# x_i gathered straight into the held rows of a graph layer, with the second bias added elsewhere

### What is the reference?

```python
# x: 50000 x 256; src, dst: 25000 edges, sorted by dst; W1: 512 x 512, W2: 512 x 256
x_i, x_j = x[dst], x[src]
feat = concatenate([x_i, x_j - x_i], axis=-1)
msg = relu(feat @ W1 + b1) @ W2 + b2
agg = segment_sum(msg, dst, 50000) / (deg + 1e-8)
out = layernorm(x + agg)          # rows without an edge: layernorm(x)
```

### Which lines change?

x_i is gathered into its slot of `hold`, and the separate buffer `xi` is gone; `hold` grows from 21 to 23 slots. For groups below 20 GpSimd adds b2 to the held row in place, once the group's x_i has been transposed. For the groups from 20 on, ScalarE adds b2 to layer 2's PSUM banks in place, and VectorE's addition is gone. A gather waits for the scatters of the group that held its slot. In step 20 GpSimd issues its gathers, the last block's row and the wait for the stored blocks in another order. The broadcast of b2 moves from ScalarE's to SyncE's queue.

```diff
@@ -40,7 +40,7 @@
 SLOTS = 5
 ACT_ROWS = 3
 FILL_STEPS = 20
-HOLD = FILL_STEPS + 1
+HOLD = FILL_STEPS + 3
 ROWS_WITH_GATHERS = 168
 AHEAD = 3
 FIRST_BLOCKS = 7
@@ -117,7 +117,6 @@
         w2_raw = hold[:, HOLD - 3].rearrange("p t f -> p (t f)").rearrange("p (c n) -> p c n", c=HC)
         tail = hold[0:TAIL, HOLD - 7]
 
-        xi = sb("xi", [P, 2, TILES, FEAT], F32)
         xj = sb("xj", [P, 2, TILES, FEAT], F32)
         xt_hi = sb("xt_hi", [P, 2, KC, GROUP], F32R)
         xt_lo = sb("xt_lo", [P, 2, KC, GROUP], F32R)
@@ -130,6 +129,7 @@
 
         ident = sb("ident", [P, P], F32)
         b2_row = sb("b2_row", [P, FEAT], F32)
+        b2_col = sb("b2_col", [P, MC], F32)
         b1_col = sb("b1_col", [P, HC], F32)
         eps = sb("eps", [P, 1], F32)
         ends_same = sb("ends_same", [1, EROWS], F32)
@@ -174,7 +174,8 @@
         scattered = [sem(f"scattered{slot}") for slot in range(HOLD)]
         xt_turned = sem("xt_turned")
         xt_hi_done, xt_lo_done = sem("xt_hi_done"), sem("xt_lo_done")
-        residual = sem("residual")
+        residual, biased = sem("residual"), sem("biased")
+        b2_wide = sem("b2_wide")
         l1_done, l2_done = sem("l1_done"), sem("l2_done")
         h_done, h_lo_done = sem("h_done"), sem("h_lo_done")
         summed = sem("summed")
@@ -284,6 +285,7 @@
             sp.dma_start(tail, x[BLOCKS * BLOCK:NODES, :].rearrange("(p r) f -> p r f", p=TAIL)).then_inc(tail_in, 16)
             sp.wait_ge(same_ready, 1)
             sp.dma_start(same_dram.rearrange("(q e) -> q e", e=EROW), same_bf[:, :]).then_inc(same_out, 16)
+            sp.dma_start(b2_row[:, :], b2.partition_broadcast(P)).then_inc(b2_wide, 16)
             for blk in ahead_blocks():
                 b = blk[0] + SLOTS - 1
                 store_block(blk)
@@ -336,14 +338,17 @@
 
             def gather_start(s, par):
                 wait(pool, xt_turned, KC * (s - 2) + KC)
-                wait(pool, residual, (s - 2) + 1)
+                if s == HOLD - 7:
+                    pool.wait_ge(tail_out, 16)
+                if s >= HOLD:
+                    pool.wait_ge(scattered[s % HOLD], 16 * TILES * (s // HOLD))
 
             def gather(s, par, part):
 
-                rows, landing, first = (xi, xi_in, TILES) if part < 2 else (xj, xj_in, 0)
+                rows, landing, first = (hold[:, s % HOLD], xi_in, TILES) if part < 2 else (xj[:, par], xj_in, 0)
                 for t in range(2 * (part % 2), 2 * (part % 2) + 2):
                     nc.gpsimd.indirect_dma_start(
-                        rows[:, par, t], None, x,
+                        rows[:, t], None, x,
                         bass.IndirectOffsetOnAxis(ap=take[:, s, first + t:first + t + 1], axis=0))\
                         .then_inc(landing[par], 16)
 
@@ -354,10 +359,10 @@
                     hold[:, s % HOLD, t], None, bounds_check=NODES - 1, oob_is_err=False)\
                     .then_inc(scattered[s % HOLD], 16)
 
-            def add_residual(s, par):
-
-                wait(pool, xi_in[par], landed(s, par, 16 * TILES))
-                nc.gpsimd.tensor_tensor(hold[:, s % HOLD], xi[:, par],
+            def add_b2(s):
+
+                pool.wait_ge(xt_turned, KC * s + 2)
+                nc.gpsimd.tensor_tensor(hold[:, s % HOLD], hold[:, s % HOLD],
                                         b2_row[:, :].unsqueeze(1).broadcast_to([P, TILES, FEAT]),
                                         ALU.add).then_inc(residual, 1)
 
@@ -366,14 +371,15 @@
                 gather_start(s, s)
                 for part in range(HC):
                     gather(s, s, part)
-            pool.wait_ge(b2_in, 16)
+
+            pool.wait_ge(b2_wide, 16)
 
             def step(u, par, phase):
                 gathers = live(u + 2) and not (u < 0)
                 blocks = parts(step_blocks(u, phase))
                 rows = row_parts(u, phase)
                 if phase == "fill" and live(u):
-                    add_residual(u, par)
+                    add_b2(u)
                 if gathers:
                     gather_start(u + 2, par)
                 for c in range(HC):
@@ -382,16 +388,23 @@
                     if phase == "fill":
                         for blk in blocks[c]:
                             normalise_rows(before(blk))
+                    if u == FILL_STEPS and c == 1:
+                        normalise_rows(LAST_BLOCK)
+                    if u == FILL_STEPS and c < HC - 1:
+                        continue
+                    if u == FILL_STEPS:
+                        blocks_written()
+                        rows[HC - 1] = sum(rows, [])
                     for s, t in rows[c]:
                         scatter(s, t)
 
+            def blocks_written():
+                for slot in range(SLOTS):
+                    pool.wait_ge(node_out[slot], 16 * len(range(slot, BLOCKS, SLOTS)))
+                pool.wait_ge(tail_out, 16)
+                pool.wait_ge(cols_ready, 3)
+
             fill_steps(step)
-            normalise_rows(LAST_BLOCK)
-
-            for slot in range(SLOTS):
-                pool.wait_ge(node_out[slot], 16 * len(range(slot, BLOCKS, SLOTS)))
-            pool.wait_ge(tail_out, 16)
-            pool.wait_ge(cols_ready, 3)
             scatter_steps(step)
 
 
@@ -406,9 +419,9 @@
                           src[FULL * EROW:EDGES].rearrange("(q e) -> q e", q=1)).then_inc(src_in, 16)
             act.dma_start(w1_raw, W1.rearrange("(k p) n -> p k n", p=P)).then_inc(w1_in, 16)
             act.dma_start(w2_raw, W2.rearrange("(c p) n -> p c n", p=P)).then_inc(w2_in, 16)
-            with nc.allow_non_contiguous_dma(reason="512 biases, once"):
+            with nc.allow_non_contiguous_dma(reason="768 biases, once"):
                 act.dma_start(b1_col[:, :], b1.rearrange("(c p) -> p c", p=P)).then_inc(b1_in, 16)
-            act.dma_start(b2_row[:, :], b2.partition_broadcast(P)).then_inc(b2_in, 16)
+                act.dma_start(b2_col[:, :], b2.rearrange("(m p) -> p m", p=P)).then_inc(b2_in, 16)
 
             def root(blk):
                 b, slot, _ = blk
@@ -444,6 +457,13 @@
                 nc.scalar.activation(h_hi[:, c], l1[:, c % 2], ACT.Relu, bias=b1_col[:, c:c + 1])
                 nc.scalar.activation(l1[:, c % 2], l1[:, c % 2], ACT.Relu, bias=b1_col[:, c:c + 1])\
                     .then_inc(h_done, 1)
+
+            def add_bias(s, par):
+
+                act.wait_ge(l2_done, HC * s + HC)
+                for m in range(MC):
+                    nc.scalar.activation(l2[:, par, m], l2[:, par, m], ACT.Identity, bias=b2_col[:, m:m + 1])\
+                        .then_inc(biased, 1)
 
             def edge_root(s, par):
                 act.wait_ge(e_var, s + 1)
@@ -482,11 +502,14 @@
             nc.scalar.activation(t_std[:, :], t_stats[:, :, 2], ACT.Sqrt, bias=eps[0:TAIL, :], scale=1.0 / FEAT)\
                 .then_inc(tail_root, 1)
             act.wait_ge(b1_in, 16)
+            act.wait_ge(b2_in, 16)
 
             def step(u, par, phase):
                 blocks = parts(step_blocks(u, phase))
                 rows = row_parts(u, phase)
                 for c in range(HC):
+                    if c == 2 and live(u - 1) and u - 1 >= FILL_STEPS:
+                        add_bias(u - 1, 1 - par)
                     if live(u + 1) and live(u):
                         split_x(u + 1, 1 - par, c)
                     for blk in blocks[c][:1]:
@@ -540,10 +563,10 @@
                 elif k == 2:
                     pe.wait_ge(xj_in[par], landed(s, par, 16 * TILES))
                 wait(pe, xt_lo_done, KC * s + k - 1)
-                rows = xi if k < 2 else xj
+                rows = hold[:, s % HOLD] if k < 2 else xj[:, par]
                 for t in range(TILES):
                     last = nc.tensor.transpose(turn[:, k % 2, t * P:(t + 1) * P],
-                                               rows[:, par, t, (k % 2) * P:(k % 2 + 1) * P], ident[:, :])
+                                               rows[:, t, (k % 2) * P:(k % 2 + 1) * P], ident[:, :])
                 last.then_inc(xt_turned, 1)
 
             def layer1(s, par, c):
@@ -723,15 +746,6 @@
             nc.vector.scalar_tensor_tensor(out=t_shift[:, :], in0=t_stats[:, :, 1], scalar=-1.0, in1=t_rstd[:, :],
                                            op0=ALU.mult, op1=ALU.mult).then_inc(tail_ready, 1)
 
-            def add_residual(s, par):
-                dve.wait_ge(xi_in[par], landed(s, par, 16 * TILES))
-                slot = s % HOLD
-                if s >= HOLD:
-                    dve.wait_ge(scattered[slot], 16 * TILES * (s // HOLD))
-                nc.vector.tensor_tensor(hold[:, slot], xi[:, par],
-                                        b2_row[:, :].unsqueeze(1).broadcast_to([P, TILES, FEAT]),
-                                        ALU.add).then_inc(residual, 1)
-
             def split_h(s, c):
                 dve.wait_ge(h_done, HC * s + c + 1)
```

(12 more changed lines are left out.)

### What does the profiler show before the change?

How to read it: one execution, slowest core, us unless ns; L and a number is a source line. 1 busy time by engine, 2 the same in 40 slices (tenths; PEclk the granted TensorE clock), 3 DMA queues, 4 the chain that set the end, 5 groups by cost and what they waited for, 6 DMA issues and landing times.

```text
span 999.8 us, 14153 instructions
## 1 busy us (share of the span) xinstructions
PE 944.1 (94%) x4715; PEld 791.3 (79%) x4715; DVE 719.8 (72%) x1339; ACT 629.3 (63%) x1235; POOL 703.0 (70%) x711
## 2 busy tenths in 40 slices
PE   2599999999999999999999999999999999999991
PEld 1478888888888888878888888888888888888891
DVE  5669999989989999866566566666656656656553
ACT  3777787787777777765555555555555555555662
POOL 6557666666666666557777777777777777777764
PEclk9799999999999999999999999999999999999996
DMA  7999889989989989822222323332333333333321
GB/s 234 310 315 312 307 302 316 314 308 309 321 303 312 318 305 315 294 75 73 80 76 82 95 85 88 98 95 90 96 98 95 96 102 94 95 104 100 94 85 52
DMA packets 65557, 181.04 MB, mean 181 GB/s; under 512 B 14245, under 2 KB 22074, under 8 KB 65484
## 3 DMA queue, kind: packets, MB, share of 16 engines
q1 hardware_dynamic: 35416, 108.99, 30.5%
q0 software_dynamic: 28224, 69.34, 23.4%
q10 hardware_dynamic: 1844, 1.81, 0.6%
HBM read 110.91 MB, written 76.94 MB: 188 GB/s over the span
## 4 chain that ended last, share of the span: by engine, by line
PE 86%; DMA 3%; ACT 3%; DVE 2%; issue 2%; POOL 2%; POOLq 0%; ACTq 0%; DVEq 0%
PE l L559 17%; PE l L555 17%; PE l L557 17%; PE turn L545 8%; PE l L571 8%; PE l L569 8%; PE l L570 8%; PE l L587 4%; DMA xj<-in_x_dram,take 1%; POOL out_dram L352 1%; ACT node L425 1%; DMA xi<-in_x_dram,take 1%; ACT l L445 1%; DVE n_stats L659 1%; DMA node<-in_x_dram 1%
## 5 line engine op out<-in xcount | busy, mean ns | idle before, releaser
L555 PE MATMUL l<-xt_hi,w_hi 128*128 128x512 f32 (+1 forms) x784 | 315.3, 402 | 0.0
L559 PE MATMUL l<-xt_hi,w_lo 128*128 128x512 f32 (+1 forms) x784 | 307.2, 392 | 0.0
L557 PE MATMUL l<-xt_lo,w_hi 128*128 128x512 f32 (+1 forms) x784 | 306.3, 391 | 0.0
L444 ACT ACTIVATE h_hi<-l,b_col 128x512 fp32r<-128x512 f32 x196 | 134.3, 685 | 255.5 <-PE l L559 255.0
L737 DVE TENSOR_TENSOR h_lo<-l,h_hi 128x512 fp32r<-128x512 f32 x196 | 135.3, 690 | 182.5 <-ACT l L445 182.5
L352 POOL DMA_INDIRECT out_dram<-hold,put x196 | 202.6, 1033 | 64.0 <-issue 57.3
L345 POOL DMA_INDIRECT xj<-in_x_dram,take x196 | 208.1, 1061 | 53.8 <-issue 45.2
L345 POOL DMA_INDIRECT xi<-in_x_dram,take x196 | 191.5, 977 | 76.6 <-issue 43.7
L425 ACT ACTIVATE node<-node,n_shift,n_rstd 128x256 f32<-128x256 f32 x294 | 155.2, 594 | 46.9 <-DVE n_shift L673 46.9
L678 DVE TENSOR_TENSOR xt_lo<-turn,xt_hi 128x512 fp32r<-128x512 f32 x196 | 133.4, 681 | 57.4 <-ACT xt_hi L439 57.0
L559 PEld LDWEIGHTS l<-xt_hi,w_lo 128*128 128x128 f32 x784 | 148.1, 189 | 31.4
(11 more groups left out here) (76 smaller groups left out, 873.8 us busy)
## 6 DMA issues: line engine op xcount, KB each, us to landing
node<-in_x_dram SPq DMA_DIRECT2D x97, 512.0 KB, 6.3
out_dram<-node SPq DMA_DIRECT2D x97, 512.0 KB, 5.0
same<-same_dram SPq DMA_DIRECT2D x49, 128.0 KB, 3.3
xi<-in_x_dram,take POOLq DMA_INDIRECT x196, 3.0
xj<-in_x_dram,take POOLq DMA_INDIRECT x196, 3.7
out_dram<-hold,put POOLq DMA_INDIRECT x196, 2.4
hold<-in_L_gnn_W_dram ACTq DMA_DIRECT2D x1, 1024.0 KB, 11.6
hold<-in_L_gnn_W_dram ACTq DMA_DIRECT2D x1, 512.0 KB, 15.0
```

What stands on the lines that cost most here:

```text
L555: nc.tensor.matmul(l1[:, c % 2, cut], w1_hi[:, k, cols], xt_hi[:, par, k, cut], start=(k == 0), stop=False)
L557: nc.tensor.matmul(l1[:, c % 2, cut], w1_hi[:, k, cols], xt_lo[:, par, k, cut], start=False, stop=False)
L559: last = nc.tensor.matmul(l1[:, c % 2, cut], w1_lo[:, k, cols], xt_hi[:, par, k, cut], start=False, stop=(k == KC - 1))
```

### How long did it take before?

| what | value |
| --- | --- |
| median time of 3 runs | 1003.05 us (1001.48 to 1004.5) |
| profiled execution: time, span | 1001.66 us, 999.8 us |
| TensorE matmul (PE) busy | 944.1 us, 94% |
| VectorE (DVE) busy | 719.8 us, 72% |
| GpSimd (POOL) busy | 703.0 us, 70% |
| ScalarE (ACT) busy | 629.3 us, 63% |
| chain that ended last | PE 86%, DMA 3%, ACT 3%, DVE 2%, POOL 2% |

### Did it help?

Run time stayed within half a per cent, down by 0.17%.

| what | before | after |
| --- | --- | --- |
| median time (12 runs each) | 1003.17 us (1001.48 to 1004.5) | 1001.27 us (1000.45 to 1002.7) |
| ratio after / before, 95% interval | | 0.9983 (0.9976 to 0.9991) |
| span of the profiled execution | 999.8 us | 998.6 us |
| VectorE busy | 719.8 us | 689.5 us |
| ScalarE busy | 629.3 us | 660.7 us |

The account below looks back on a forecast made before the run. The prediction took TensorE as the bound from about 100 to 975 us. It summed 1003.05 - 2.4 (gaps closing) + 2.8 (wait at the end) = 1003.4 us, no change, with a range of 1000.3 to 1006.3 us.

Parts of the forecast that it names:

- short gaps before a transpose of xj: Scatter phase: TensorE, otherwise mostly busy, loses only these gaps; they should close, for -2.4 us.
- They are worth 2.4 us: Scatter phase: the gain from closing TensorE's gaps, read as 2.44 us together in four windows.
- four windows of TensorE: Scatter phase: window length minus TensorE busy time, 10 - 9.37, 10 - 9.47, 10 - 9.33 and 8 - 7.39, together 2.44 us.
- GpSimd's step, near 18.6 us: Scatter phase: 8 gathers and some 6.2 scatters at 1.3 us apiece nearly fill TensorE's step of roughly 19 us.
- a head start of 5 to 9 us: Start of scatter phase: GpSimd enters some 5 to 9 us earlier, its first gathers no longer behind the last block's store.
- the time stayed within 0.3%: Whole kernel: the outcome of a time within 0.3% of the kernel before, given chance 0.63.
- The VectorE addition that goes was off the path: Scatter phase: removing VectorE's addition was given no gain, as it was off the path.
- ScalarE's two passes per step: Scatter phase: 0.65 us each, fitting in the several microseconds between the scan and the transposes back.
- a bias pass behind four normalisations: End of kernel: the last scans wait for ScalarE's bias pass, first scan near 981.2 instead of 978.34, +2.8 us.

### Why the prediction missed by 2 us, and for which reason the kernel got faster

The main cause of the measured outcome is that VectorE's addition of b2 to the held rows (1.21 us, once a step, in the second phase) is gone. It lengthened one DMA issue of GpSimd in nearly every step from some 0.97 us to as much as 1.94, and so made GpSimd the pace of that phase. With an addition of a zero row put back on VectorE at the old place, and the wait for the last block's store put back ahead of the second phase's first gathers, the kernel took 1005.56 us; with that wait alone put back, 1001.32 us, as much as the whole change (1001.27). The addition is thus worth 4.2 us, and the change loses 2.9 us of it again at the end.

**TensorE bounds the second phase but for short gaps before a transpose of xj; the gaps close.** They did, though not for the reason given. The waits of TensorE's weight loads from 430 to 975 us, before and then after:

```profile
PEld turn L545 <- DMA xj<-in_x_dram,take: 5.3, 7, 1.1
PEld turn L545 <- DVE xt_lo L678: 1.9, 1, 1.9
PEld turn L545 <- DMA xi<-in_x_dram,take: 0.2, 1, 0.2
```

```profile
PEld turn L568 <- DVE xt_lo L701: 1.9, 1, 1.9
```

TensorE's wait for VectorE's `xt_lo` is 1.9 us in both, so it was not VectorE's own lateness that held TensorE.

**They are worth 2.4 us.** Here the sum failed. That was length minus busy time of four windows of TensorE. The records of a busy TensorE overlap (a matmul of 0.39 us starts every 0.23 us), and part of a gap is hidden in them. By the distance from one step's transposes of the sums back to the next step's, the four long steps were 0.87, 0.79, 0.90 and 0.85 us above the 19.02 us of a step without a gap, together 3.4 us, where the four windows showed 2.44. Two more steps were 0.29 us over, and the rest was some 0.01 to 0.1 us in others: 27 steps took 517.78 us before and 513.55 after, 4.2 us less. With 4.2 for 2.4 the sum comes to 1003.05 - 4.2 + 2.8 = 1001.7 us, beside 1001.27 measured. Such a gain of 1.4 us lies inside the interval of the measured one, 0.9 to 2.4 us.

**GpSimd's step, near 18.6 us, is shorter than TensorE's 19; a head start of 5 to 9 us at the phase's begin closes the gaps.** This is the failed mechanism. The 18.6 us came from 1.3 us for each of 14.2 issues (8 gathers and 168/27 scatters; the product is 18.5). In the kernel before, GpSimd issued 356 times in the 480 us from 460 us on, and its idle time was only some 0.30 us before each issue: 1.348 us from one to the next, 19.17 us a step, above the 19.02 of an unhindered TensorE and equal to the 19.18 that TensorE's steps then took. GpSimd was the pace. After, an issue takes 0.989 us and some 0.30 to the next, so 18.3 us a step, and GpSimd's scatters now wait for ScalarE's rows. Scatters and gathers of xj in those 480 us (busy us, mean ns; idle before, by releaser), before and then after:

```profile
L352 POOL DMA_INDIRECT out_dram<-hold,put x156 | 162.4, 1041 | 47.5 <-issue 47.2 <-ACT hold L464 0.3
L345 POOL DMA_INDIRECT xj<-in_x_dram,take x100 | 112.6, 1126 | 30.5 <-issue 22.9 <-ACT hold L464 7.6
```

```profile
L357 POOL DMA_INDIRECT out_dram<-hold,put x157 | 159.7, 1017 | 63.9 <-issue 39.7 <-ACT hold L484 24.2
L350 POOL DMA_INDIRECT xj<-in_x_dram,take x102 | 98.7, 968 | 31.1 <-issue 29.3 <-ACT hold L484 1.8
```

The head start did come: the first gather of that phase stood at 422.11 us after, at 431.87 before. But with the wait for the store put back ahead of these gathers (1001.32 us) the gaps stayed away all the same. Only with an addition back on VectorE is the head start worth something: 1005.56 us without it and 1003.36 with it, 2.2 us, because it postpones the first gap. That the gaps closed as forecast, and that the time stayed within 0.3%, was therefore luck: a gain of 4.2 us from a cause that the prediction had put at nothing met a loss of 2.9 us at the end.

**The VectorE addition that goes was off the path.** It was off VectorE's path, and it was on GpSimd's: the prediction put it at nothing without asking who runs slower beside it. The profile of before had a sign of it: on its page the gathers of xj took 1061 ns in the mean and those of xi, of the same size, 977; and by the trace the longest issue of xj took 1923 ns. The Trainium skill (page "SBUF — State Buffer", section "Who interferes with whom") says that a VectorE instruction with two SBUF inputs contends with a GpSimd instruction that reads SBUF. The trace agrees: the addition reads two SBUF tensors, the issue beside it takes its row numbers from SBUF and took 1.84 us; beside VectorE's pass with one input from PSUM an issue took 0.95. The runs show the delay; that SBUF is where the two meet is not shown by them.

**ScalarE's two passes per step fit into the slack between the scan and the transposes back.** They did: after the change the steps are 19.02 or 19.03 us without exception from group 20 to 46, though VectorE's scans wait for ScalarE up to 1.5 us.

**At the end the last scans wait for a bias pass behind four normalisations: +2.8 us.** It was 2.9 us (19.94 against 17.06 us from group 47's transposes back to the last scatter's issue). With the last group's bias pass alone moved ahead of the normalisations the kernel took 998.88 us, 2.4 us less.

### What carries over to other kernels?

Before an instruction is written off as being off the path, look at the spread of the durations of its neighbours on other engines: an operation that nobody waits for can still lengthen those that somebody waits for. A co-bottleneck engine is judged by its start-to-start pace over many steps, not by the duration of a typical instruction; here 1.30 against 1.35 us turned the verdict. What gaps cost is read from a mark that recurs once a step, and an addition moved into an engine's queue is placed by what waits for it in the last step, too.

### What did the runs show of the hardware?

The GpSimd issue that meets the VectorE addition is not just slowed: it ends a nearly fixed time after the addition. In the kernel before, the addition from 521.50 ended at 522.71, and the issue from 521.72 ended at 523.56; in the run with the zero row on VectorE the addition ended at 523.88, and the issue at 524.76. That is 0.85 and 0.88 us later, nearly the whole 0.95 to 1.02 us of an issue alone. The 27 issues over 1.1 us that the kernel before has from 430 us on all end 0.84 to 0.89 us after an addition, whether they took 1.37 or 1.94 us; in the changed kernel none from 430 us on took more than 1.03 us.
